# Four residual-add quarters become two halves, with the late half split over VectorE and GpSimd

**Profiler page.** One profiled execution on the slowest core, in us unless ns is written; L12 is line 12 of the kernel. 1 busy time (PEld: TensorE's weight loads), 2 busy tenths in 40 slices (PEclk: granted clock), 3 DMA queues, 4 the chain that ended last, 5 costly groups with the idle time before them and its releaser, 6 DMA issues. The chain is left out here.

```text
span 2941.8 us, 71688 instructions
## 1 busy us (share of the span) xinstructions
PE 2648.3 (90%) x25688; PEld 2420.0 (82%) x25688; DVE 2092.7 (71%) x5091; ACT 1329.4 (45%) x2119; POOL 282.8 (10%) x788
## 2 busy tenths in 40 slices
PE   5888869999999999988978898986999999999992
PEld 3666659999999999984567777766999999999992
DVE  6888856677667677788138888886667667667663
ACT  2666662236652222225646666652225664222220
POOL 1111110000000001121000101010000000000451
PEclk9999989999999999998979999998999999999996
DMA  4333321000000000019436677754000000000199
GB/s 95 87 86 86 86 90 77 0 4 0 0 5 0 0 0 0 0 41 386 106 54 98 97 113 106 106 84 144 0 0 5 0 0 4 0 0 0 31 190 115
DMA packets 548010, 168.86 MB, mean 57 GB/s; under 512 B 532144, under 2 KB 532784, under 8 KB 541488
## 3 DMA queue, kind: packets, MB, share of 16 engines
q1 hardware_dynamic: 451456, 136.27, 21.5%
q10 hardware_dynamic: 96432, 30.93, 6.2%
HBM read 100.07 MB, written 67.11 MB: 57 GB/s over the span
## 5 line engine op out<-in xcount | busy, mean ns | idle before, releaser
L297 PE MATMUL L_conv<-L_x_hi,L_w_hi 128*128 128x248 f32 (+2 forms) x5040 | 1208.3, 278 | 36.8 <-DVE L_w_lo L260 29.1
L297 PE MATMUL L_conv<-L_x_hi,L_w_lo 128*128 128x248 f32 (+2 forms) x5040 | 1201.8, 278 | 0.0
L170 ACT ACTIVATE L_row_b<-S,L_bias 128x256 f32 (+1 forms) x1008 | 513.5, 510 | 1079.9 <-DVE L_x_hi L238 1069.5
L297 PEld LDWEIGHTS L_conv<-L_x_hi,L_w_hi 128*128 128x128 f32 x5040 | 952.9, 189 | 38.1 <-issue 29.3
L297 PEld LDWEIGHTS L_conv<-L_x_hi,L_w_lo 128*128 128x128 f32 x5040 | 954.1, 189 | 0.0
L248 DVE SCALAR_TENSOR_TENSOR S<-L_conv,L_neg_bias,L_row_b 128x256 f32 (+1 forms) x1008 | 487.8, 484 | 442.0 <-PE L_conv L302 436.2
L302 PE MATMUL L_conv<-L_x_lo,L_w_hi 128*128 128x248 f32 (+2 forms) x5040 | 744.1, 278 | 0.0
L302 PEld LDWEIGHTS L_conv<-L_x_lo,L_w_hi 128*128 128x128 f32 x5040 | 655.4, 190 | 0.0
L240 DVE TENSOR_TENSOR L_x_lo<-S,L_x_hi 128x256 fp32r<-128x256 f32 x1016 | 432.4, 426 | 34.7
L238 DVE TENSOR_SCALAR L_x_hi<-S 128x256 fp32r (+1 forms) x1016 | 303.4, 299 | 41.5 <-PEq L47 6.2
L633 PE MATMUL dc_conv<-dc_xz_hi,dc_w_hi 128*128 128x512 f32 x384 | 170.8, 445 | 6.5 <-DVE dc_w_lo L760 6.5
(11 more groups left out here) (210 smaller groups left out, 2782.9 us busy)
## 6 DMA issues: line engine op xcount, KB each, us to landing
dc_raw<-x SPq DMA_DIRECT2D x32, 512.0 KB, 6.6
x_scratch<-dc_raw SPq DMA_DIRECT2D x16, 1024.0 KB, 7.6
at_res<-x_scratch SPq DMA_DIRECT2D x64, 256.0 KB, 6.3
x_scratch<-at_res SPq DMA_DIRECT2D x64, 256.0 KB
fs_buf<-x_scratch SPq DMA_DIRECT2D x32, 512.0 KB, 7.0
sh_G<-x_scratch ACTq DMA_DIRECT2D x56, 256.0 KB, 5.5
out<-fs_buf SPq DMA_DIRECT2D x48, 256.0 KB, 6.1
lp_band<-band ACTq DMA_DIRECT2D x13, 512.0 KB, 7.6
```

Source lines behind the costliest of these rows:

```text
L170: nc.scalar.activation(row_b[p][:, :, :], line(k, at_step(k, i), p), ACT.Identity, bias=bias[:, k:k + 1]).then_inc(row_b_ready[p], 1)
L297: nc.tensor.matmul(out[:, to, :], w[:, k % SLOTS, s * P:(s + 1) * P], x_hi[p][:, at, :], start=(s == PADJ and n == 0), stop=False)
```

**Old kernel.**

| | before |
|---|---|
| median of 3 runs | 2943.57 us (2939.5 to 2947.67) |
| the profiled execution's own time | 2943.57 us |
| its span | 2941.8 us |
| PE busy | 2648.3 us (90%) |
| DVE busy | 2092.7 us (71%) |
| ACT busy | 1329.4 us (45%) |
| POOL busy | 282.8 us (10%) |
| first late add of VectorE | at 2888.5 us |

**Reference program.**

```python
# L3_conv: four sweeps, each row or column depends on the one before it
def step(prev, row):
    new = row + jax.nn.relu(_conv1d(prev, w, b))
    return (new, new)
...
out = _sweep(x, w_d, b_d, axis=2, reverse=False)
out = _sweep(out, w_u, b_u, axis=2, reverse=True)
out = _sweep(out, w_r, b_r, axis=3, reverse=False)
out = _sweep(out, w_l, b_l, axis=3, reverse=True)
...
x = x + _L2_conv_ref(_gn(x), ...)          # x3 in the kernel
x = x + _L3_conv_ref(_gn(x), ...)          # the sum at the end
```

**Patch.** The residual is kept whole in DRAM, `[B, P, J * W]`, and not as two contiguous halves, so a load of an item reads rows of 128 bytes with gaps where it read 4 KB runs, and attention's stores write rows of 128 bytes with gaps. The buffers fall from 17 to 13. The early sum covers items 0 to 15 alone, four pieces of 8 rows x 32 columns each, two per step from step 31 on; items 16 to 31 are added whole after the sweep, two of three by VectorE and the third by GpSimd. With 13 buffers the loads of items 29 to 31 move into the final sum, on SyncE's queue. All late stores go through ScalarE's queue.

```diff
@@ attention, store of x3
-                        dst = x3[bass.ds(m, 1), g, parts[q], :].rearrange("a p (i w) -> (a p) i w", i=J)
+                        dst = x3[bass.ds(m, 1), parts[q], :].rearrange("a p (i w) -> (a p) i w", i=J)[:, :, g * J:(g + 1) * J]
@@
-BUFS = 17
+BUFS = 13
 PART = W // 2
-FINE = W // 4
+PIECES = 4
 ITEMS = 2 * B
@@ class FinalSum
     def load(self, sp, item):
         if item >= BUFS:
-            sp.wait_ge(self.stored[item % BUFS], 32)
-        sp.dma_start(self.buf[item % BUFS][:, :, :].rearrange("p i w -> p (i w)"), self.x3[item % B, 1 - item // B]).then_inc(self.loaded[item % BUFS], 16)
...
+            sp.wait_ge(self.stored[item % BUFS], 32 * (item // BUFS))
+        src = self.x3[item % B].rearrange("p (i w) -> p i w", w=W)[:, :, self.columns(item)]
+        sp.dma_start(self.buf[item % BUFS][:, :, :], src).then_inc(self.loaded[item % BUFS], 16)
+
+    def store(self, eng, item):
+        rows = self.out[item % B].rearrange("c (i q) w -> q c i w", q=2)
+        for q in range(2):
+            eng.dma_start(rows[q][:, :, self.columns(item)],
+                          self.buf[item % BUFS][q * HALF:(q + 1) * HALF, :, :]).then_inc(self.stored[item % BUFS], 16)
...
     def early_sync(self, sp):
         for item in range(B):
-            sp.wait_ge(self.piece_summed, 2 * (B + item + 1))
-            for q in range(2):
-                self.store(sp, item, q)
+            sp.wait_ge(self.early_summed, PIECES * (item + 1))
+            self.store(sp, item)
             if item >= 2:
                 self.load(sp, item - 2 + BUFS)
-        for item in range(B - 2 + BUFS, ITEMS):
+        for item in range(B - 2 + BUFS, B + BUFS):
             self.load(sp, item)
...
     def early_pool(self, pool, split_done):
-        for quarter in (3, 2, 1):
-            for n in range(B):
-                item = self.item(n, quarter)
-                pool.wait_ge(self.loaded[item % BUFS], 16 * (item // BUFS + 1))
-                for half in range(2):
-                    split_done(STEPS - quarter * FINE + n, half)
-                    self.add(self.nc.gpsimd, n, quarter, slice(half * J // 2, (half + 1) * J // 2)).then_inc(self.piece_summed, 1)
+        for item in range(B):
+            pool.wait_ge(self.loaded[item % BUFS], 16 * (item // BUFS + 1))
+            for piece in range(PIECES):
+                split_done(STEPS - PART + (item * PIECES + piece) // 2, piece % 2)
+                self.add(self.nc.gpsimd, item, slice(piece * J // PIECES, (piece + 1) * J // PIECES)).then_inc(self.early_summed, 1)
+
+
+POOL_ITEMS = [item for item in range(B, ITEMS) if item % 3 == 2]
+DVE_ITEMS = [item for item in range(B, ITEMS) if item % 3 != 2]
 
 
 def final_sum(nc, final):
...
         @block.sync
         def _(sp):
-            for n in range(B):
-                sp.wait_ge(final.late_summed, n + 1)
-                final.store(sp, B + n, 1)
+            for item in range(B + BUFS, ITEMS):
+                final.load(sp, item)
...
         @block.scalar
         def _(act):
-            for n in range(B):
-                act.wait_ge(final.late_summed, n + 1)
-                final.store(act, B + n, 0)
+            for item in range(B, ITEMS):
+                wait_sum(act, item)
+                final.store(act, item)
 
         @block.vector
         def _(dve):
-            dve.wait_ge(final.piece_summed, 2 * 3 * B)
-            for item in range(B, ITEMS):
+            for item in DVE_ITEMS:
                 dve.wait_ge(final.loaded[item % BUFS], 16 * (item // BUFS + 1))
-                final.add(nc.vector, item - B, 0).then_inc(final.late_summed, 1)
+                final.add(nc.vector, item).then_inc(final.late_summed["dve"], 1)
+
+        @block.gpsimd
+        def _(pool):
+            for item in POOL_ITEMS:
+                pool.wait_ge(final.loaded[item % BUFS], 16 * (item // BUFS + 1))
+                final.add(nc.gpsimd, item).then_inc(final.late_summed["pool"], 1)
@@ build
-    x3 = nc.dram_tensor("x3_scratch", [B, 2, P, J * PART], F32, kind="Internal").ap()
+    x3 = nc.dram_tensor("x3_scratch", [B, P, J * W], F32, kind="Internal").ap()
```

More of the change, by code:

```diff
@@ L1935, in __init__, with columns, add @@
         self.stored = [sem(f"stored{u}") for u in range(BUFS)]
[L1936 to L1944, removed]
+        self.early_summed = sem("early_summed")
+        self.late_summed = {"dve": sem("late_summed_dve"), "pool": sem("late_summed_pool")}
+    def columns(self, item):
+        return slice(PART, W) if item < B else slice(0, PART)
     def load(self, sp, item):
         if item >= BUFS:
-            sp.wait_ge(self.stored[item % BUFS], 32)
-        sp.dma_start(self.buf[item % BUFS][:, :, :].rearrange("p i w -> p (i w)"), self.x3[item % B, 1 - item // B]).then_inc(self.loaded[item % BUFS], 16)
[L1951 to L1959, removed]
+            sp.wait_ge(self.stored[item % BUFS], 32 * (item // BUFS))
[6 more added lines that the diff above has]
+                          self.buf[item % BUFS][q * HALF:(q + 1) * HALF, :, :]).then_inc(self.stored[item % BUFS], 16)
+    def add(self, eng, item, rows=slice(0, J)):
+        cells = self.buf[item % BUFS][:, rows, :]
+        return eng.tensor_tensor(cells, cells, columns_of(self.S, item % B)[:, rows, self.columns(item)], ALU.add)
     def preload(self, sp):
@@ L1980, in early_pool, with wait_sum @@
     def early_pool(self, pool, split_done):
-        for quarter in (3, 2, 1):
-            for n in range(B):
-                item = self.item(n, quarter)
-                pool.wait_ge(self.loaded[item % BUFS], 16 * (item // BUFS + 1))
-                for half in range(2):
-                    split_done(STEPS - quarter * FINE + n, half)
-                    self.add(self.nc.gpsimd, n, quarter, slice(half * J // 2, (half + 1) * J // 2)).then_inc(self.piece_summed, 1)
-def final_sum(nc, final):
+        for item in range(B):
[5 more added lines that the diff above has]
+DVE_ITEMS = [item for item in range(B, ITEMS) if item % 3 != 2]
+def final_sum(nc, final):
+    def wait_sum(eng, item):
+        if item in POOL_ITEMS:
+            eng.wait_ge(final.late_summed["pool"], POOL_ITEMS.index(item) + 1)
+        else:
+            eng.wait_ge(final.late_summed["dve"], DVE_ITEMS.index(item) + 1)
     with nc.Block() as block:
```

**Effect.** Change in run time: +0.55%.

| | before | after |
|---|---|---|
| median | 2944.05 us (8 runs, 2939.5 to 2953.68) | 2962.52 us (8 runs, 2956.04 to 2966.43) |
| ratio | | 1.0055, 95% interval 1.0043 to 1.0067 |
| span of the profiled execution | 2941.8 us | 2957.7 us |
| the four sweeps of the last layer, first to last VectorE instruction | 879.5 us (2006.7 to 2886.2) | 879.4 us (2003.5 to 2882.9) |
| the tail: last sweep instruction to the end | 55.6 us | 74.8 us |

The kernel is slower, by 0.55% or 16 us by the ratio and by 18.5 us by the two medians of 8 runs. Up to the last layer the two kernels do the same work, except that attention's stores now leave gaps. That part ended 3.2 us earlier in the profiled execution after, and over all the kernels of this document, two of which have the stores without gaps, the last layer began anywhere from 1999.3 to 2007.0 us.

The account below looks back on a forecast made before the run. The prediction took TensorE to bound the sweep's end and, after about 2888 us, stores to DRAM alone at 174 GB/s. It summed 2943.6 + 1 + 12 + 6 + 15 = 2977.6 us and predicted 2977 us, range 2958 to 2994.

Parts of the forecast that it names:

- the single queue for the late stores: Tail: 32 late stores on one queue, about 1.8 us each against 1.4 us on two queues, +12 us.
- SyncE's lateness at the barrier: Sweep's end: SyncE needs about 7.3 us per item against 6.9, so late adds start 11 to 19 us later, +15 us.
- No gain in the sweep: End of the fourth sweep: TensorE is busy throughout, so fewer GpSimd adds there win nothing.
- Late adds: Tail: adds run far ahead of the stores, so twice the elements per add costs only the first one, about +1 us.
- The forecast's rival: Tail: one queue carries 209 GB/s with stores alone, saving 8 us; about 2941 us if SyncE's loads hide; faster 0.03.
- Three loads in the tail: Tail: three late items loaded there, 1.6 MB, 9 us at 174 GB/s, partly filling the second queue, +6 us.
- The strided residual: Residual in 128-byte rows: a load costs about two stores, 3.6 us, within the barrier term; stores' DRAM spread counted nothing.
- Attention's stores with gaps: Attention: its stores already had 128-byte rows in SBUF, so their spread in DRAM was counted as nothing.

**Why the direction was right and the size wrong.**

The forecast was slower, 2977 us, +33 us, in a range from 2958 to 2994; measured were 2962.5 us against 2944.1, +18 us (+16 us by the ratio), near the lower end of the range and about half of the forecast change. The direction and the place were right: all of it is the tail, the time from the last instruction of the last sweep to the end, which grew from 55.6 to 74.8 us in the profiled executions. Two large terms of the sum were mis-sized: the single queue for the late stores, +12 us, costs nothing, and SyncE's lateness at the barrier, +15 us, came to 9.7 us.

**Main cause.** Transfers that ran under the TensorE-bound sweep before now run behind it, where the DMA engines set most of the time: 12.37 MB move in the tail instead of 8.42 MB. The extra 3.95 MB are item 15's stores and six late loads of 512 KB (and some rest in flight). They are there because the early sum finishes an item only every second step, the last one at the very end of the sweep, and because 13 buffers let a late item be loaded only when an early one is stored. Part by part, the 19.2 us by which the tail grew are: 9.7 us more wait at the barrier between sweep and final sum (12.0 against 2.3 us), 3.6 us more from the first late add to the first late store (4.6 against 1.0 us), 5.9 us more from there to the end (58.2 against 52.3 us). Giving the kernel 17 buffers again took four of the six loads out of the tail: 65.9 us, and the median fell to 2950.9 us (ratio 1.0031 to the kernel before). Finishing the early items twice as fast took item 15's stores and three loads out: 64.2 us, though the sweeps then took 15.2 us longer. The rest of the growth is not the number of bytes alone: loads of rows of 128 bytes take longer than contiguous ones, and the first late store waits for a longer add.

**No gain in the sweep: right.** The forecast said that fewer adds of GpSimd win nothing while TensorE is busy throughout. TensorE was busy for all 60 us of a stretch of the changed kernel (2780 to 2840 us), and the four sweeps took 879.5 us before and 879.4 us after.

**Late adds, +1 us forecast: the price of one add was right, the sharing was missed.** An add of a whole half item takes VectorE 1.86 us, twice the 1.01 us of before. Given to both engines it takes 4.5 us on either: they take turns. The first add cost 4.57 us and so 3.6 us more than before. With all late adds on VectorE the tail fell by only 1.7 us, since the first store came 2.7 us sooner but the time from it to the end grew by 1.0 us. The Trainium skill, "SBUF — State Buffer", section "SBUF: two separate sides", calls the port pair that VectorE and GpSimd share "an **exclusive lock**, not a bandwidth split". The trace agrees: GpSimd's add began at 2894.85 us and ran 2.85 us, VectorE's began at 2894.87 and ended 4.57 us later, which is about 2.85 + 1.86.

**One queue for the late stores, +12 us forecast: wrong, it costs 0.** The step that failed is the reading of the issue durations in SyncE's timeline. The forecast set 1.8 us per store on one queue against 1.4 us on two, and took both from the time that SyncE needs to issue. The 3.83 us of two stores behind a load were taken as the transfer time of two stores. But the issue of two stores took 1.57 us where SyncE had been idle for 3.4 us before it, 3.4 to 3.8 us on the full queue of the kernel before, and 4.7 us on a full queue whose loads have 128-byte rows, while the issue of such a load itself took only 1.0 us. So it shows the work of whatever was ahead of it, here the load. The other figure, 44.69 us for 32 stores, ends before the last transfers do: at the 174 GB/s measured with two queues a store of 256 KB takes 1.5 us. What can be read is the whole cycle: in the kernel before, two stores and a load took 5.0 us (from 2794.58 to 2854.69 us, twelve cycles). This is the first of them:

```profile
2794.58 1.30 SPq L1949 DMA_DIRECT2D fs_buf<-x_scratch  x1
2795.92 3.64 SPq L1954 DMA_DIRECT2D out<-fs_buf  x2
2799.60 1.28 SPq L1949 DMA_DIRECT2D fs_buf<-x_scratch  x1
```

If the two stores take 3.0 us of it, as at 174 GB/s, the load took 2.0 us and not the 1.29 us of its own issue. In the kernel after, one queue moved 173 GB/s with stores alone; with the stores on two queues again the tail stayed at 74.8 us. The forecast's rival, that one queue carries 209 GB/s with stores alone, did not hold either; its 2941 us does not come out of the sum, as 2943.6 + 1 - 8 is about 2937 us. The Trainium skill, "DMA: Bandwidth & Descriptors", section "Issuing engines are not separate DMA queues", says that transfers run on the same 16 DMA engines whichever engine issued them, and that issuing from several saves only the sequencer's time. The trace agrees: 173 and 174 GB/s.

**Three loads in the tail, +6 us forecast: right.** Without them, with 17 buffers, the time from the first late store to the end fell from 58.2 to 52.2 us.

**SyncE late at the barrier, +15 us forecast: right in kind, too large.** The wait at the barrier grew by 9.7 us. The forecast had a load with 128-byte rows at 3.6 us and SyncE falling behind at 7.3 us per item. In the kernel with the early adds at twice the pace, where the queue never runs empty, a cycle of two stores and such a load took 5.74 us (2807.64 to 2859.27, nine cycles), so the load takes about 2.7 us, with the stores counted at 3.0 us again; at the changed kernel's pace of one item in 6.9 us SyncE kept up, idle for 3.4 us after each load, and only what belongs to the last item was left. And the wait does not cost its full length: most of the transfers in it have to be made anyway. With the three loads moved out of the wait, it fell by 7.8 us and the tail by 4.7 us.

**The strided residual, counted as nothing on the store side, counts on the load side.** The forecast had it inside the barrier term. With contiguous halves put back alone, the tail fell by 6.7 us, and the median to 2953.1 us (ratio 1.0041 to the kernel before).

In sum: for the late adds, the single queue, the three loads and the barrier +1, +12, +6 and +15 us were forecast, and +3.6, 0, +5.9 and +9.7 us measured in the trace. That the terms of the tail can be removed together, with 17 buffers and contiguous halves and VectorE alone, was not tried, so how far their savings add up stays open. Attention's stores with gaps, counted as nothing, show no cost that these traces resolve: from the start of attention's first residual load to that of its last store it took 521.6 us before and 521.7 us after, and over all the kernels 518.9 to 523.2 us with the gaps and 517.1 and 521.6 us without.

**What to carry to other kernels.**

Count the bytes that a schedule leaves behind the last compute instruction: here each 512 KB cost 2 to 3 us in the tail (2.0 us for each of the three loads beside the late stores, about 2.5 us as the mean of the 3.95 MB), while the same bytes under the sweep left it at 879.4 us. Moving a wait is worth only the idle time of the bound resource inside it, so look at the DMA share in the wait before giving it a price. Take transfer times from whole cycles of a full queue or from GB/s in a window, never from the length of a single issue.

**What the runs showed of the hardware.**

- Whether 128-byte rows of stores come through one queue or two, 173 to 174 GB/s pass; the DMA share reads 1.03 in one case and 1.61 in the other, so a share above 1 is no reserve and no gain.
- Stores and loads of 128-byte rows together moved 201 to 207 GB/s, where stores alone moved 173.
- 512 KB loaded with 128-byte rows took about 2.7 us of a full queue and with 4 KB rows about 2.0 us, if the two stores beside it are counted at the rate of stores alone.
- GpSimd adding for 48.9 of 60 us slowed the VectorE instructions on SBUF operands, 425 to 971 ns and 294 to 705 ns, but not the one that reads a PSUM tile and one SBUF tile (484 and 472 ns), and lengthened the sweeps by 15.2 us. At 30.3 of 60 us the same adds slowed no VectorE instruction, and TensorE stayed busy throughout.
